# A batch's expert tiles moved into the next batch's merged attention stretch, one gelu group per tile

**Profiler page.** The page is one execution under the profiler, slowest core; times in us unless marked ns, Lnnn a source line. Parts: engine busy times, 40 slices in busy tenths (PEclk is TensorE's granted clock), DMA queues, the critical chain, the costliest instruction groups (busy, mean ns, idle before and its releaser), DMA issues. The chain is left out here.

```text
span 2376.1 us, 48948 instructions
## 1 busy us (share of the span) xinstructions
PE 1771.5 (75%) x18112; PEld 1077.1 (45%) x18176; DVE 1406.9 (59%) x2755; ACT 1006.5 (42%) x1800; POOL 679.0 (29%) x694
## 2 busy tenths in 40 slices
PE   2789887577388898858648889884955888987594
PEld 1445444356154454436524445443742544544373
DVE  3977765642486776464249677646425866763632
ACT  1455555233235454522333555452323455545242
POOL 0443331201333433130133343313022423431302
PEclk9899999789689998968868999996886898989697
DMA  4300000343130000035222000004522300000442
GB/s 162 71 4 4 2 4 4 93 129 86 52 61 4 4 2 4 4 104 128 79 55 55 5 4 2 4 4 124 121 77 56 43 4 5 2 4 4 134 118 75
DMA packets 124709, 112.71 MB, mean 47 GB/s; under 512 B 24600, under 2 KB 107288, under 8 KB 123032
## 3 DMA queue, kind: packets, MB, share of 16 engines
q1 hardware_dynamic: 120368, 101.01, 16.6%
q0 software_dynamic: 4096, 8.40, 1.2%
HBM read 80.46 MB, written 26.80 MB: 45 GB/s over the span
## 5 line engine op out<-in xcount | busy, mean ns | idle before, releaser
L966 ACT ACTIVATE P<-PS 128x1024 f32<-128x1024 f32 (+3 forms) x384 | 306.5, 811 | 331.4 <-PE PS L653 166.7
L822 DVE TENSOR_REDUCE mx<-PS 128x2 f32<-128x1024 f32 (+3 forms) x384 | 362.3, 953 | 77.1 <-PE PS L632 41.2
L694 PE MATMUL PS<-w_qkv,hT 128*128 128x512 f32 x384 | 208.2, 642 | 2.7 <-ACT V_A L995 2.7
L1088 POOL TENSOR_TENSOR nrm<-nrm,minus_half 128x16 f32<-128x16 f32 x64 | 193.0, 3016 | 5.3
L671 PE MATMUL PS<-P,Vst 128*9 128x512 f32 (+3 forms) x1536 | 169.3, 514 | 24.7 <-ACT P L966 23.9
L1768 POOL DMA_INDIRECT y_in<-y_dram,slot_ids x64 | 60.6, 947 | 437.5 <-DMA y_dram<-y_exp 419.2
L653 PE MATMUL PS<-Qs,Ks 51*128 51x512 bf16 (+3 forms) x768 | 133.0, 348 | 54.3 <-DVE mx L822 38.5
L628 PE MATMUL PS<-Ks,Qs 48*128 48x512 bf16 (+3 forms) x768 | 136.1, 350 | 29.8 <-DVE sm L878 23.4
L1729 ACT ACTIVATE h_exp<-PS,w_up 128x128 f32<-128x128 f32 x368 | 104.9, 368 | 100.5 <-PE PS L1484 100.5
L1095 POOL TENSOR_TENSOR qk<-ra,nrm 128x1024 f32<-128x1024 f32 x64 | 123.0, 1922 | 73.7 <-issue 38.1
L1077 POOL COPY V_C<-V_A 64x520 f32<-64x520 f32 x56 | 35.2, 628 | 375.5 <-ACT V_A L995 240.8
(11 more groups left out here) (226 smaller groups left out, 4052.0 us busy)
## 6 DMA issues: line engine op xcount, KB each, us to landing
w_up<-in_w_e SPq DMA_DIRECT2D x92, 258.0 KB, 2.8
parts_dram<-parts SPq DMA_DIRECT2D x96, 128.0 KB, 2.3
w_e<-in_w_e SPq DMA_DIRECT2D x8, 1024.0 KB, 7.9
Ks<-parts_dram SPq DMA_DIRECT2D x192, 32.0 KB
y_dram<-y_exp SPq DMA_DIRECT2D x92, 64.0 KB, 1.9
Qs<-parts_dram SPq DMA_DIRECT2D x48, 96.0 KB
Ks<-parts_dram SPq DMA_DIRECT2D x96, 48.0 KB
xg<-xg_dram SPq DMA_DIRECT2D x12, 384.0 KB, 4.6
```

What stands on the lines that cost most here:

```text
L694: pe.matmul(bank(use, n), hT[:, 128 * i:128 * i + 128], w_qkv[:, l, INNER * third:INNER * third + INNER], start=True, stop=True).then_inc( ...
L822: dve.reduce_max(mx[:, G % 2, 2 * p:2 * p + 2, i % 4, lo // 512], two_banks(("ma", "mb"), m, hi - lo), AX.X).then_inc(S("max_read"), 1)
L966: act.activation(P[:, n % NP, :, 0:hi - lo], two_banks(("ka", "kb"), n, hi - lo), ACT.Exp, scale=1.0 / math.sqrt(DH)).then_inc(S("exp"), 1)
L1088: pool.tensor_tensor(flat, flat, minus_half[:, 0:2 * LH], ALU.pow).then_inc(S("nrm"), 1)
```

**Starting point.**

| | before |
|---|---|
| median of three executions | 2377.82 us (2372.94 to 2380.89) |
| profiled execution: time, span | 2377.5 us, 2376.1 us |
| granted clock of TensorE, mean | 0.871 |
| busy: TensorE, VectorE, ScalarE, GpSimd | 1771.5, 1406.9, 1006.5, 679.0 us |

**Reference program.**

```python
x = L0_attn_x                                   # (4, 1024, 128), float32
xn = layernorm(x)
x = x + causal_attention(xn)                    # 16 heads of 8, rope, softmax
      + local_transformer(xn)                   # 2 layers: window attention (8 heads of 64), gated ffn
xn = layernorm(x)
x = x + linear_attention(xn)                    # 16 heads of 8, elu + 1, causal running sums
      + experts(xn)

def experts(xf):                                # 8 experts, the best 2 of each token
    weights, indices = top_k(xf @ gate_w.T + gate_b, 2); weights = softmax(weights)
    for e in range(8):
        w_e = sum(weights * (indices == e))
        h = gelu(xf @ w1[e] + b1[e])            # 128 -> 512
        out = out + w_e * (h @ w2[e] + b2[e])   # 512 -> 128
```

**Change tried.** The tiles of a batch (load, turn, first matmuls, gelu, second matmuls, store, gather, sum, output) leave the second layer and become steps of the plan of the next batch's merged stretch, one about every 10.5 us of the plan. The gelus of each tile are a step of their own (groups of 1) among the exponentials. The first batch is taken out of the loop, since no tiles are due in it; the last batch's tiles run by themselves behind the loop. First and second weights of a tile come in one transfer (two buffers in the merged stretch, six at the end). The running sum moves to a buffer of its own (`x_sum`), the position tables come from DRAM tile by tile (`xpos_dram`), the gates' steps stand later in the second layer's plan, and some buffers there are no longer shared.

```diff
+        def plan_tiles(plan, q, place, span, end):
+            nx, nt, nw, nh, ny, ng = [x.shape[1] for x in (q.xg, q.xgT, q.w, q.h, q.y, q.y_in)]
+            groups = [range(s, min(s + q.group, NS)) for s in range(0, NS, q.group)]
+            for G, group in enumerate(groups):
+                for s in group:
+                    t = place(s)
+                    plan.add("SP", "e_load", s, t - 0.5 * span, 0.1, [s >= nx and ("PE", "e_turn", s - nx)], landing=2.5)
+                    plan.add("SP", "e_fetch", s, t - 0.4 * span, 0.4, [s >= nw and ("PE", "e_down", s - nw)], landing=4.5)
+                    plan.add("PE", "e_turn", s, t, 0.2, [("SP", "e_load", s)], [("gx", s)])
+                    plan.add("DVE", "e_turn", s, t + 0.02 * span, 0.25, [("PE", "e_turn", s), s >= nt and ("PE", "e_up", s - nt)], (), [("gx", s)])
+                    plan.add("PE", "e_up", s, t + 0.1 * span, 0.95, [("DVE", "e_turn", s), ("SP", "e_fetch", s)], [("ue", s)])
+                    plan.add("PE", "e_down", s, t + 0.4 * span, 0.95, [("ACT", "e_gelu", G)], [("de", s)])
+                    plan.add("ACT", "e_keep", s, t + 0.5 * span, 0.25, [("PE", "e_down", s), s >= ny and ("SP", "e_keep", s - ny)], (), [("de", s)])
+                    plan.add("SP", "e_keep", s, t + 0.55 * span, 0.1, [("ACT", "e_keep", s)], landing=2.4)
+                plan.add("ACT", "e_gelu", G, place(group[-1]) + 0.2 * span, q.tables + 1.2 * len(group),
+                         [("PE", "e_up", s) for s in group] + [s >= nh and ("PE", "e_down", s - nh) for s in group], (), [("ue", s) for s in group])
+            for n in range(2 * NT):
+                plan.add("POOL", "e_gather", n, end + 1.3 * n, 1.25, [("SP", "e_keep", s) for s in range(NS - ny, NS)] + [n >= ng and ("DVE", "e_combine", n - ng)], landing=2.5)
+                plan.add("DVE", "e_combine", n, end + 4.0 + 1.3 * n, 0.35, [("POOL", "e_gather", n)])
...
+        def layer0(out_before):
...
+                if out_before is not None:
+                    q = tile_buffers(attn, 1, 2.6, xg=2, xgT=1, w=2, h=2, y=2, y_in=2)
+                    plan_tiles(plan, q, lambda s: 4.0 + 10.5 * s, 10.0, 262.0)
                 plan.run()
...
+                        def tables(n):
+                            if n >= NXP:
+                                sp.wait_ge(S("k_rot"), n - NXP + 1)
+                                sp.wait_ge(S("q_rot"), n - NXP + 1)
+                            sp.dma_start(xp[:, n % NXP].rearrange("p k d -> p (k d)"), xpos_dram[:, n, :]).then_inc(S(f"xp_in{n % NXP}"), 16)
...
-                at.update({("gates", 0): 3.0, ("weigh", 0): 4.0, ("place", 0): 3.5, ("slots", 0): 3.6, ("kinds", 0): 3.7, ("turn_gates", 0): 12.0})
+                at.update({("gates", 0): 15.0, ("weigh", 0): 16.0, ("place", 0): 15.5, ("slots", 0): 15.6, ("kinds", 0): 15.7, ("turn_gates", 0): 17.0})
...
-                for s in range(NS):
-                    add("PE", "turn_x", s, 0.2, [("SP", "load", s // 6)], uses=("gx",))
-                    add("DVE", "turn_x", s, 0.25, [("PE", "turn_x", s), s >= 2 and ("PE", "up", s - 2)], frees=("gx",))
-                    add("SP", "fetch", s, 0.1, [("DVE", "kinds", 0), s >= NW and ("ACT", "gelu", s - NW)], landing=3.0)
-                    add("PE", "up", s, 0.95, [("DVE", "turn_x", s), ("SP", "fetch", s)], uses=("ue",))
-                    add("ACT", "gelu", s, 1.2, [("PE", "up", s), s >= 2 and ("PE", "down", s - 2)], frees=("ue",))
-                    add("PE", "down", s, 0.95, [("ACT", "gelu", s)], uses=("de",))
-                    add("ACT", "keep_y", s, 0.25, [("PE", "down", s), s >= NY and ("SP", "keep_y", s - NY)], frees=("de",))
-                    add("SP", "keep_y", s, 0.1, [("ACT", "keep_y", s)], landing=2.4)
...
+        def last_tiles(out_before):
+            with ExitStack() as where:
+                q = tile_buffers(where, 1, 0.0, xg=6, xgT=3, w=6, h=3, y=4, y_in=4)
+                plan3 = Plan((0, 1, 2, 3, 4, 5, 6, 7))
+                plan_tiles(plan3, q, lambda s: 2.2 * s, 8.0, 60.0)
+                plan3.run()
...
+        norm0(x_dram[0])
+        layer0(None)
+        layer1()
+        with nc.Fori(0, B - 1) as b:
+            norm0(x_later[b])
+            layer0(out_dram[b])
+            layer1()
+        last_tiles(out_dram[B - 1])
```

More of the change, by code:

```diff
@@ L2 @@
 from contextlib import ExitStack
+from dataclasses import dataclass
 import numpy as np
@@ L72, in constant_arrays @@
     return c
+@dataclass
+class Tiles:
+    group: int
+    tables: float
+    xg: object
+    xgT: object
+    w: object
+    h: object
+    y: object
+    y_in: object
 class Plan:
@@ L87, in add @@
     def add(self, engine, step, k, at, us, after=(), uses=(), frees=(), landing=0.0):
-        self.todo[engine, step, k] = (at, us, [x for x in after if x] + ([(engine, step, k - 1)] if k else []), uses, frees, landing)
+        self.todo[engine, step, k] = (at, us, [x for x in after if x], uses, frees, landing)
     def earliest(self, name):
@@ L92, in earliest @@
         t = self.free.get(name[0], 0.0)
+        if (name[0], name[1], name[2] - 1) in self.todo:
+            return None
         for x in after:
@@ L160, in build @@
         xg_out = ctx.enter_context(nc.semaphore("xg_out"))
-        y_arrived = [ctx.enter_context(nc.semaphore(f"y_arrived_{i}")) for i in range(NT)]
+        y_arrived = [ctx.enter_context(nc.semaphore(f"y_arrived_{i}")) for i in range(4)]
         sems, of_phase = [], {}
@@ L210, in build @@
         x_tok = sb("x_tok", [128, NT, D])
+        x_sum = sb("x_sum", [128, NT, D])
+        gk = sb("gk", [128, 2, NT])
+        slot_ids = sb("slot_ids", [128, 2, NT], U32)
+        owner_ids = sb("owner_ids", [128, NS], U32)
         xs_tok = sb("xs_tok", [128, NT, D])
@@ L351, in restack @@
                     eng.dma_start(rows, src[:, part].rearrange("h g d t -> (g d) h t")).then_inc(sem, 16)
-        ones_dram = c["ones"]
+        ones_dram, earlier_dram, numbers_dram = c["ones"], c["earlier"], c["numbers"].partition_broadcast(128)
         x_dram = a["x"].rearrange("b (i p) d -> b p i d", p=128)
+        x_later = a["x"][1:].rearrange("b (i p) d -> b p i d", p=128)
         out_dram = out.rearrange("b (i p) d -> b p i d", p=128)
-        with nc.Fori(0, B) as b:
+        FREED_BY = {"ue": 4}
@@ new lines, in build, with tile_buffers @@
+        W_DOWN = EH + 4
+        def tile_buffers(where, group, tables, xg, xgT, w, h, y, y_in):
+            return Tiles(group, tables, sb("xg", [128, xg, D], F32, where), sb("xgT", [128, xgT, 128], F32, where), sb("w_exp", [128, w, W_DOWN + 4 * D], F32, where),
+                         sb("h_exp", [128, h, 4, 128], F32, where), sb("y_exp", [128, y, D], F32, where), sb("y_in", [128, y_in, D], F32, where))
+        def plan_tiles(plan, q, place, span, end):
[17 more added lines that the diff above has]
+                plan.add("DVE", "e_combine", n, end + 4.0 + 1.3 * n, 0.35, [("POOL", "e_gather", n)])
+            for hf in range(2):
+                plan.add("SP", "e_store", hf, end + 30.0 + hf, 0.2, [("DVE", "e_combine", NT * hf + NT - 1)])
@@ new lines, in tiles_on_tensor, with turn, up, down @@
+        def tiles_on_tensor(pe, q, bank, free_bank):
+            def turn(s):
+                pe.wait_ge(S(f"xg_in{s % q.xg.shape[1]}"), 16 * (s // q.xg.shape[1] + 1))
+                free_bank("gx", s)
+                pe.transpose(bank("gx", s, 0, 128), q.xg[:, s % q.xg.shape[1], :], ident[:]).then_inc(S("xg_turned"), 1)
+            def up(s):
+                n, w = q.w.shape[1], q.w[:, s % q.w.shape[1]]
+                pe.wait_ge(S(f"w_exp_in{s % n}"), 16 * (s // n + 1))
+                pe.wait_ge(S("xgT"), s + 1)
+                free_bank("ue", s)
+                for c in range(4):
+                    last = pe.matmul(bank("ue", s, 128 * c, 128 * c + 128), w[:, 128 * c:128 * c + 128], q.xgT[:, s % q.xgT.shape[1], :], start=True, stop=True)
+                last.then_inc(S("e_up"), 1)
+            def down(s):
+                w = q.w[:, s % q.w.shape[1]]
+                pe.wait_ge(S("e_gelu"), 4 * s + 4)
+                free_bank("de", s)
+                for c in range(4):
+                    last = pe.matmul(bank("de", s, 0, D), q.h[:, s % q.h.shape[1], c, :], w[:, W_DOWN + D * c:W_DOWN + D * c + D], start=(c == 0), stop=(c == 3))
+                last.then_inc(S("e_down"), 1)
+            return {"e_turn": turn, "e_up": up, "e_down": down}
@@ new lines, in tiles_on_vector, with turn, combine @@
+        def tiles_on_vector(dve, q, bank):
+            def turn(s):
+                n = q.xgT.shape[1]
+                dve.wait_ge(S("xg_turned"), s + 1)
+                if s >= n:
+                    dve.wait_ge(S("e_up"), s - n + 1)
+                dve.tensor_copy(q.xgT[:, s % n, :], bank("gx", s, 0, 128)).then_inc(S("xgT"), 1)
+            def combine(m):
+                (i, k), n = divmod(m, 2), q.y_in.shape[1]
+                dve.wait_ge(y_arrived[m % n], 16 * (m // n + 1))
+                if k:
```

(131 more changed lines are left out.)

162 lines of the change are left out of this document (43 added, 119 removed).

**Estimate beforehand.** The prediction took TensorE to run near its limit in the merged stretch (334 of 402 us busy); -296 (second layers) + 90 (last tiles) + 138 (three stretches) = -68, so 2310 us, range 2225 to 2400 us.

**After the run.** New time over old: 0.9656, so faster.

| | before | after |
|---|---|---|
| median of four executions | 2378.12 us (2372.94 to 2380.89) | 2295.82 us (2293.66 to 2297.49) |
| ratio to before, 95% interval | | 0.9656 (0.9637 to 0.9675) |
| profiled execution: time, span | 2377.5, 2376.1 us | 2293.66, 2291.9 us |

What follows compares the result with a forecast made beforehand.

Steps and rivals of the forecast that it cites:

- The second layer gets shorter by 74 us a batch: Second layer of all four batches: without tiles and about 24 of the gathers' 26 us, 74 us shorter, 296 in all.
- 24 for the gathers: End of the second layer, where TensorE holds nothing: about 24 of the 26 us of gathers and adding up go.
- 42 us for the chunks alone: Second layer's linear attention: the remaining 26 us of TensorE and 29 us of VectorE chain from chunk to chunk, estimated 42 us.
- The last batch's tiles cost 90 us alone: After the last batch: tiles run alone at about 2.6 us each, plus start, gathers and store, 90 us.
- Each of three merged stretches grows by 46 us: Merged stretches that take in the other three batches' tiles: 46 us longer a batch, 138 in all.
- TensorE's need of 387 us at 90% busy: Merged stretch with tiles: TensorE would be busy 387 of 402 us, and at 90% busy needs 430 us.
- ScalarE's blocks and held PSUM banks: Merged stretches with tiles: 4 us blocks on ScalarE, with more PSUM banks held, would raise TensorE's 430 us.
- TensorE's added work is 53 us a stretch: Merged stretches with tiles: the tiles' matmuls, 23 x 4 x (293 + 282) ns, add 53 us to TensorE.
- ScalarE's blocks of gelus and table loads as the way to a slower kernel (2412 us): Merged stretches: ScalarE's blocks and scarce banks hold up the chain, growth 80 us and not 46; slower had chance 0.20.
- A clock above 0.93 might lower the growth: Merged stretches with tiles: a granted clock higher than 0.93 would lower TensorE's 430 us; no size given.

**Why the prediction was right, and where its terms were off.**

The main cause of the gain: the second layer lost the tiles and the gathers behind them, 85 to 89 us a batch, and the merged stretches of three batches took the tiles back for 50 to 59 us each, since against the stretch without tiles they added only 38 to 42 us to TensorE's busy time there and a wait of 14 to 23 us; a tail of 91 us was paid once. In sums: -343 (second layers) + 160 (three merged stretches) + 4 (the first batch's) + 91 (tail) + 4 (start) = -84 us, and the kernel went from 2378.1 to 2295.8 us. The forecast was 2310 us, by the same sum: -296 + 138 + 90. It came within 14 us partly by luck: what the second layers lose was forecast 47 us too low and the growth of the three stretches 22 us too low, and in the sum these two misses partly cancel.

- **The second layer gets shorter by 74 us a batch.** Right in kind, low by 11 to 15 us. In the first batch, the time from the layer's start to the first chunk fell from 51.2 to 42.5 us, from there to the first gather or the last addition from 101.0 to 48.8, and from there to the next batch's load from 29.9 to 2.3. The forecast had 50 us for the chunks (measured 52), 24 for the gathers (measured 28), and nothing for the 9 us ahead of the chunks. Those come from the gates' steps standing later: with them back at their places the chunks began at 50 to 53 us again. Those steps then lengthen the chunks' part, 48 to 49 us against 43 without them, so the net worth of that move is 2 to 5 us a layer. So the forecast's estimate of 42 us for the chunks alone was good; what it missed is that the 92 us it took them from began 9 us after the first chunk. With the gates back, the layers were still 82 to 84 us shorter than before the change.

- **The last batch's tiles cost 90 us alone.** Right: 91.4 us. Their end in the chain of waits of the changed kernel is the store of the last rows, 16 gathers 1.25 us apart, and the addition:

```profile
2263.47 1.52 DMA y_dram<-y_exp
...
2265.88 0.98 POOL y_in L480
...
2284.71 2.61 DMA y_in<-y_dram,slot_ids
2287.35 0.35 DVE x_sum L446
```

- **Each of three merged stretches grows by 46 us.** Near in size (50.6, 59.0, 49.9), but put together differently, which is luck too. The forecast took 28 us from TensorE's need of 387 us at 90% busy and 18 us for ScalarE's blocks and held PSUM banks. Measured, TensorE needed 370 to 374 us and was busy 80 to 82% of the stretch, and ScalarE's table loads cost about 5 us in all three. In the same trace, the stretches with tiles keep TensorE busy 38 to 42 us longer than the one without, and TensorE idles another 14 to 23 us in one place: before the fifth tile, for weights whose fetch stood in SyncE's queue behind stacking transfers and then took 6 to 11 us to land, where the first four tiles' weights took 4 to 5. With two fetches and two stores moved ahead of those transfers, and nothing changed on any other engine, the stretches with tiles were only 38 to 41 us longer than the one without, and the ratio to the kernel before fell from 0.9656 to 0.9525. The forecast had counted the weights' transfer for the last batch's tiles alone, and nothing for what it queues behind in a merged stretch.

- **TensorE's added work is 53 us a stretch.** The two groups of the tiles' matmuls do add up to 52 us a batch. (The forecast multiplied 4 of each a tile by the mean time of one; the rows count 8, and it comes out right because the records of neighbours overlap by about half.) But TensorE's busy time rose by only 38 us from the stretch without tiles to the first one with them. In that stretch's trace the tiles' matmuls, with the turns, cover 59 us, 12 of which other matmuls' records cover too; and the other matmuls cover 323 us, 9 less than in the stretch without tiles. So a sum over groups counts as added what partly overlaps other work; why the other matmuls cover less is not shown. Doubling the first matmuls of each tile, expected to add 27 us, lengthened the busy time by 20 to 22 us and a stretch by 15 to 17.

- **ScalarE's blocks of gelus and table loads as the way to a slower kernel (2412 us).** That fell. ScalarE did take the load, 278 us busy in a stretch instead of 200, with 154 table loads of 1283 ns in place of 40. With the tiles' gelu replaced by the identity, which needs no load, and the order on every engine kept, 120 loads went away and the kernel took 2298.9 us against 2295.8: no gain. Part of that is a longer wait for weights (69 us in all against 57); beside it the loads' 154 us of ScalarE were worth about 5 us. The Trainium skill, page ScalarE: Activation LUTs, section Table sets: the hidden batching unit, asks to batch calls by table set; by that rule a gelu between exponentials, tile by tile, is to be avoided. Here the measurement decides otherwise, as ScalarE was busy 61% of the stretch (278 of 459 us) and TensorE set its length. The same page's section What ACT_TABLE_LOAD costs gives about 1283 ns for a load, and this trace agrees: 1283 ns in each of its groups. The section adds a drain, for about 2.66 us a switch; that doesn't show here, as 115 of the 154 loads stand with less than 0.2 us of idle time on either side.

- **A clock above 0.93 might lower the growth.** It didn't rise above that: 0.93, 0.92 and 0.92 in the stretches with tiles, 0.93 in the one without. But the same three batches had 0.89, 0.91 and 0.90 in the kernel before; what that rise is worth was not measured apart.

What stays open: whether the gelus themselves, or PSUM banks held by tiles, cost anything was not tried apart. With the four queue entries moved, the stretches grew by 38 to 41 us and TensorE's busy time by 39 to 44, so little room is left for either.

**What to carry to other kernels.**

Work moved out of a stage that it alone keeps alive, into one with another bottleneck, is priced, to begin with, by the busy time that it adds to the engine that limits the receiving stage (here 38 to 42 us of TensorE for growths of 50 to 59); time on an engine with slack may cost next to nothing (here 154 us of table loads, worth about 5). Then look for a single long wait: where one in-order DMA queue serves both streams, the newcomers' fetches and stores can stand behind a block of the host's transfers, and four entries moved ahead of it took the ratio to the kernel before from 0.9656 to 0.9525 here. When a wait is taken away and another appears in its place, see whether the same queue stands behind both before giving the idea up.

**What was not expected of the hardware.**

120 table loads, 154 us of ScalarE in one kernel, could go without the time falling (2298.9 against 2295.8 us). And TensorE's wait for one 514 KB transfer issued right behind the stacking transfers varied from 14.2 to 23.1 us between the three stretches of one execution, though the same program ran in each. About 5 of these 9 us lie between the transfer's issue and its landing (5.7 to 10.8 us); why the landing varies is not shown.
